# The attention half of a fused layer: x normalised on ScalarE, v split from PSUM, weight preparation in six steps, another order of the work

## What was changed

ScalarE, not VectorE, normalises x, as scale * x + offset for each tile: VectorE makes minus the mean, GpSimd the offset from it. A projected tile is copied from PSUM in two pieces by ScalarE, q and k to SBUF as they are and v rounded into its high part; v's low part is made on VectorE straight from PSUM, not on GpSimd from SBUF. The PSUM bank of a projection is therefore free after VectorE's subtraction, not after ScalarE's copy. The weight preparation is cut into six steps of VectorE's list that run in the first period; its sources lie in another buffer. The lists of all four engines are in another order (the three long ones are not shown).

```diff
     "gpsimd": [
-        ("project", -1, 1, 1), ("norm", 0, 0), ("project", -1, 1, 2), ("project", -1, 1, 3),
-        ("norm", 0, 1), ("project", 0, 0, 0), ("project", 0, 0, 1), ("project", 0, 0, 2),
-        ("project", 0, 0, 3), ("project", 0, 1, 0),
+        ("project", -4, 0, 0), ("project", -4, 0, 1), ("norm", -4, 1), ("project", -4, 0, 2),
+        ("project", -4, 0, 3), ("project", -4, 1, 0), ("project", -4, 1, 1), ("project", -4, 1, 2),
+        ("project", -4, 1, 3), ("norm", -3, 0),
...
-        qkv = [room(1) for t in range(G)]
+        qk = [room(1)[:, 0:3 * HS] for t in range(G)]
 
         wqkv_f = probs[1][:, 0, :].rearrange("p (c n) -> p c n", c=DC)
-        wo_f = probs[1][:, 1, 0:NH * D].rearrange("p (c n) -> p c n", c=NH)
-        w1_f = probs[1][:, 2, 0:DC * D].rearrange("p (c n) -> p c n", c=DC)
+        wo_f = f.first_x0[:, 0:NH, :]
+        w1_f = f.first_x0[:, NH:NH + DC, :]
...
-                        pool.wait_ge(var_ready, group + 1)
+                        pool.wait_ge(var_ready, group * 2 + 2)
                         pool.tensor_tensor(rstd[g][:], var_eps[g][:],
                                            minus_half[:].to_broadcast([P, G]),
                                            ALU.pow).then_inc(rstd_ready, 1)
+                        pool.wait_ge(rstd_ready, group + 1)
+                        at_least(pool, xn_ready, (group - GROUPS + 1) * G)
+                        pool.tensor_tensor(xn_offset[g][:], rstd[g][:], minus_mean[g][:],
+                                           ALU.mult).then_inc(offset_ready, 1)
...
-                            split_v(pool, n, i, t)
...
+                    if kind == "scale":
+                        g, = rest
+                        group = bb * GROUPS + g
+                        act.wait_ge(offset_ready, group + 1)
+
+                        at_least(act, x_turned, (group - GROUPS + 1) * DC)
+                        for t in range(G):
+                            nc.scalar.activation(xn[g][:, t, :], xt[n][:, G * g + t, :],
+                                                 ACT.Identity, bias=xn_offset[g][:, t:t + 1],
+                                                 scale=rstd[g][:, t:t + 1]).then_inc(xn_ready, 1)
+                    if kind == "prepare":
+                        act.wait_ge(wo_loaded, 16)
+                        copy(wo_hi[:], wo_f[:]).then_inc(wo_hi_ready, 1)
                     if kind == "project":
                         g, t = rest
                         tile = bb * TILES + G * g + t
                         act.wait_ge(projected, tile + 1)
 
                         at_least(act, rot_ready, tile - G + 1)
-                        at_least(act, v_ready, tile - G + 1)
-                        copy(qkv[t][:], ps[:]).then_inc(qkv_ready, 1)
+                        copy(qk[t][:], ps[:, 0:3 * HS]).then_inc(qk_copied, 1)
+                        copy(v_hi[n][:, G * g + t, :], ps[:, 3 * HS:]).then_inc(v_hi_ready, 1)
...
-            def prepare_output_and_ffn_weights():
-
-
-                dve.wait_ge(wo_hi_ready, 1)
-                low(wo_lo[:], wo_f[:], wo_hi[:]).then_inc(wo_ready, 1)
...
+            def prepare(part):
+
+                if part == 0:
+                    dve.wait_ge(wo_hi_ready, 1)
+                    low(wo_lo[:], wo_f[:], wo_hi[:]).then_inc(wo_ready, 1)
+                if part == 1:
+                    dve.wait_ge(f_loaded, 16 * len(ffn_loads))
+                    dve.wait_ge(f_consts, 2)
+                    dve.wait_ge(consts_ready, 3)
+                    dve.tensor_copy(f.w1_hi[0][:], w1_f[:]).then_inc(f_prepared, 1)
+                    dve.tensor_copy(f.b3_parts[:], f.b3_f[:]).then_inc(f_prepared, 1)
+                    dve.tensor_copy(f.ones_r[:], f.ones[:]).then_inc(f_prepared, 1)
+                if part == 2:
+                    dve.wait_ge(f_prepared, 3)
+                    dve.tensor_tensor(f.w1_lo[0][:], w1_f[:], f.w1_hi[0][:].bitcast(F32),
+                                      ALU.subtract).then_inc(f_prepared, 1)
+                    last_row = f.b3_parts[BIAS_ROWS - 1:, :]
+                    dve.tensor_tensor(last_row, f.b3_f[BIAS_ROWS - 1:, :], last_row.bitcast(F32),
+                                      ALU.subtract).then_inc(f_prepared, 1)
+                if part in (3, 4):
+                    dve.wait_ge(f_prepared, 5 + (part - 3) * DC)
+                    of = (f.w1_hi, f.w1_lo)[part - 3]
                     for k in range(DC):
-                        dve.tensor_scalar(dst[:, k, :], src[:, DC - 1 - k, :].bitcast(F32),
+                        dve.tensor_scalar(of[1][:, k, :], of[0][:, DC - 1 - k, :].bitcast(F32),
                                           f.sign[:, k:k + 1], None, ALU.mult).then_inc(f_prepared, 1)
-                for dst, src, by in ((f.b4_half, f.b4_f, 0.5), (f.gb3_half, f.gb3_f, 0.5),
-                                     (f.range_token, f.range_f, 0.3), (f.range_global, f.range_f, 0.7)):
-                    dve.tensor_scalar(dst[:], src[:], by, None, ALU.mult).then_inc(f_prepared, 1)
-
-                dve.wait_ge(f_prepared, 13)
+                if part == 5:
+                    for dst, src, by in ((f.b4_half, f.b4_f, 0.5), (f.gb3_half, f.gb3_f, 0.5),
+                                         (f.range_token, f.range_f, 0.3),
+                                         (f.range_global, f.range_f, 0.7)):
+                        dve.tensor_scalar(dst[:], src[:], by, None, ALU.mult).then_inc(f_prepared, 1)
+
+                    dve.wait_ge(f_prepared, 13)
...
+                    if kind == "prepare":
+                        prepare(*rest)
...
-                    if kind == "scale":
-                        g, = rest
-                        group = bb * GROUPS + g
-                        dve.wait_ge(rstd_ready, group + 1)
-
-                        at_least(dve, x_turned, (group - GROUPS + 1) * DC)
-                        for t in range(G):
-                            dve.tensor_scalar(xn[g][:, t, :], xt[n][:, G * g + t, :],
-                                              moments[g][:, t, 0:1], rstd[g][:, t:t + 1],
-                                              ALU.subtract, ALU.mult).then_inc(xn_ready, 1)
+                        dve.tensor_scalar(minus_mean[g][:], moments[g][:, :, 0], -1.0, None,
+                                          ALU.mult).then_inc(var_ready, 1)
...
-                        dve.wait_ge(qkv_ready, bb * TILES + i + 1)
-                        dve.tensor_copy(v_hi[n][:, i, :], qkv[t][:, 3 * HS:]).then_inc(v_hi_ready, 1)
-                        if isinstance(bb, int) and bb == g == 0:
-
-
+                        if bb == g == 0:
                             if i == 0:
                                 dve.wait_ge(tables_loaded, 32)
+                            dve.wait_ge(qk_copied, i + 1)
 
                             at_least(dve, rot_ready, i)
                             rope_cos(dve, i, t, first_cos_ready)
-                            dve.wait_ge(v_hi_ready, i + 1)
-                            split_v(dve, n, i, t)
+                        dve.wait_ge(v_hi_ready, bb * TILES + i + 1)
+                        low(v_lo[n][:, i, :], ps[:, 3 * HS:], v_hi[n][:, i, :]).then_inc(v_ready, 1)
...
-                            prepare_output_and_ffn_weights()
...
-                    return qkv_ready, bb * TILES + G * rest[0] + rest[1] + 1
+                    return v_ready, bb * TILES + G * rest[0] + rest[1] + 1
```

More of the change, by code:

```diff
@@ L56 @@
     "tensor": [
[L57 to L79, removed]
+        ("scores", 0, 0, 1), ("turn_p", -1, 3, 0), ("scores", 0, 0, 2), ("project", 0, 1, 0),
@@ new lines @@
+        ("scores", 0, 0, 3), ("turn_p", -1, 3, 1), ("turn_p", -1, 3, 2), ("project", 0, 1, 1),
+        ("project", 0, 1, 2), ("project", 0, 1, 3), ("turn_p", -1, 3, 3), ("turn_p", -1, 3, 4),
+        ("attend", -1, 3, 0), ("scores", 0, 1, 0), ("attend", -1, 3, 1), ("turn_p", -1, 3, 5),
+        ("attend", -1, 3, 2), ("attend", -1, 3, 3), ("turn_p", -1, 3, 6), ("turn_p", -1, 3, 7),
+        ("turn_p", 0, 0, 0), ("attend", -1, 3, 4), ("attend", -1, 3, 5), ("turn_p", 0, 0, 1),
+        ("scores", 0, 1, 1), ("attend", -1, 3, 6), ("scores", 0, 1, 2), ("turn_p", 0, 0, 2),
@@ new lines @@
+        ("turn_p", 0, 0, 3), ("attend", -1, 3, 7), ("attend", 0, 0, 0), ("turn_qk", 0, 1, 0),
+        ("turn_qk", 0, 1, 1), ("turn_qk", 0, 1, 2), ("scores", 0, 1, 3), ("output", -1, 1, 0),
+        ("output", -1, 1, 1), ("attend", 0, 0, 1), ("output", -1, 1, 2), ("attend", 0, 0, 2),
+        ("output", -1, 1, 3), ("attend", 0, 0, 3), ("scores", 0, 2, 0), ("scores", 0, 2, 1),
+        ("turn_p", 0, 1, 0), ("turn_p", 0, 1, 1), ("turn_p", 0, 1, 2), ("scores", 0, 2, 2),
+        ("scores", 0, 2, 3), ("turn_x", 1, 0, 0), ("turn_x", 1, 0, 1), ("scores", 0, 3, 0),
@@ new lines @@
+        ("turn_p", 0, 1, 3), ("attend", 0, 1, 0), ("attend", 0, 1, 1), ("project", 1, 0, 0),
+        ("project", 1, 0, 1), ("attend", 0, 1, 2), ("project", 1, 0, 2), ("project", 1, 0, 3),
```

(122 more changed lines are left out.)

## The computation

```python
x = x + attn(layernorm(x), Wq, Wk, Wv, Wo)   # causal, 2 query heads of 128, one shared k and v head
x = x + ffn(layernorm(x), ...)               # three cycles of a small gelu network that mixes blocks of x
...
k = apply_rope(x @ Wk.T); v = x @ Wv.T
q = apply_rope(einsum('btd,hkd->bhtk', x, Wq))
w = softmax(where(causal, einsum('bhtk,bsk->bhts', q, k) * scale, -inf))
out = einsum('bhts,bsk->bhtk', w, v) ... @ Wo.T
```

## Baseline

| what | value |
| --- | --- |
| time, median of 3 runs | 920.91 us (916.87 to 923.62) |
| span of the profiled execution | 924.4 us |
| busy in it: PE, DVE, ACT, POOL | 824.0, 716.7, 464.4, 364.5 us |
| ACT copy from PSUM of 128x512, 128x384, 128x128 | 595, 492, 278 ns |
| FFN, from about 560 us on: granted clock 660 to 924 us | 0.77 |

### Profiler output for the unedited kernel

One profiled execution on the slowest core, in us unless ns is written; L12 is line 12 of the kernel. 1 busy time (PEld: TensorE's weight loads), 2 busy tenths in 40 slices (PEclk: granted clock), 3 DMA queues, 4 the chain that ended last, 5 costly groups with the idle time before them and its releaser, 6 DMA issues. The chain is left out here.

```text
span 924.4 us, 13709 instructions
## 1 busy us (share of the span) xinstructions
PE 824.0 (89%) x4368; PEld 652.9 (71%) x4368; DVE 716.7 (78%) x1567; ACT 464.4 (50%) x1020; POOL 364.5 (39%) x377
## 2 busy tenths in 40 slices
PE   4689999999999999999999699999999999999952
PEld 3568887888888888888888467666666666666731
DVE  5779897898989979989888446967696767776575
ACT  2346565556565565656555255544454444444421
POOL 4535643465345642564430023513342333333331
PEclk9789999999999999999999899977797778777865
DMA  6000011001110111001000520000000000000001
GB/s 186 1 1 24 24 46 46 29 19 47 46 46 6 42 46 47 28 19 47 1 1 2 188 85 1 24 23 24 24 23 23 23 23 23 23 24 23 18 29 45
DMA packets 34569, 32.42 MB, mean 35 GB/s; under 512 B 3524, under 2 KB 34244, under 8 KB 34500
## 3 DMA queue, kind: packets, MB, share of 16 engines
q1 hardware_dynamic: 34500, 31.56, 10.7%
HBM read 16.88 MB, written 14.68 MB: 34 GB/s over the span
## 5 line engine op out<-in xcount | busy, mean ns | idle before, releaser
L498 ACT ACTIVATE pT_hi<-bank 128x512 fp32r<-128x512 f32 x192 | 91.2, 492 | 100.7 <-PE bank L830 91.8
L545 ACT ACTIVATE x_all<-scores_ps,neg_max 128x384 f32<-128x384 f32 (+7 forms) x128 | 94.6, 739 | 37.2 <-DVE neg_max L675 36.8
L571 DVE TENSOR_TENSOR pT_lo<-bank,pT_hi 128x512 fp32r<-128x512 f32 x192 | 100.5, 547 | 14.9 <-ACT pT_hi L498 14.9
L675 DVE TENSOR_REDUCE neg_max<-scores_ps 128x1 f32<-128x384 f32 (+7 forms) x128 | 95.9, 751 | 20.0 <-PE scores_ps L803 19.3
L830 PE MATMUL bank<-ident,x_all 128*128 128x128 f32 x576 | 91.8, 277 | 16.5 <-DVE pT_lo L571 16.2
L376 POOL TENSOR_TENSOR rope_a<-x_all,cos_sb 128x384 f32<-128x384 f32 x60 | 61.5, 1025 | 106.6 <-ACT x_all L498 102.3
L1324 PE MATMUL cycle_ps<-h,w_sb 128*128 128x512 f32 x192 | 92.4, 617 | 12.0 <-ACT h L1090 12.0
L830 PEld LDWEIGHTS bank<-ident,x_all 128*128 128x128 f32 x576 | 66.0, 141 | 28.9 <-DVE pT_lo L571 21.7
L1039 POOL TENSOR_TENSOR h_w<-h,w_sb 128x256 f32<-128x256 f32 x48 | 36.4, 759 | 119.8 <-ACT h L1104 119.8
L722 PE MATMUL oT_ps<-pT_hi,v_hi 128*128 128x512 f32 x192 | 76.9, 400 | 1.6 <-issue 1.6
L1270 PE MATMUL made_ps<-x0T_hi,w_hi 128*128 128x512 f32 x128 | 71.0, 554 | 2.7 <-DVE x0T_lo L1136 2.7
(11 more groups left out here) (132 smaller groups left out, 2177.6 us busy)
## 6 DMA issues: line engine op xcount, KB each, us to landing
x_all<-x SPq DMA_DIRECT2D x16, 512.0 KB, 4.0
out<-x_all SPq DMA_DIRECT2D x16, 512.0 KB, 2.9
x<-x_all SPq DMA_DIRECT2D x12, 512.0 KB, 2.9
x_all<-x SPq DMA_DIRECT2D x6, 1024.0 KB, 6.3
x_all<-wqkv SPq DMA_DIRECT2D x1, 512.0 KB, 5.1
sin_sb<-sin_t SPq DMA_DIRECT2D x1, 512.0 KB, 6.9
cos_sb<-cos_t SPq DMA_DIRECT2D x1, 256.0 KB, 5.7
x_all<-wo SPq DMA_DIRECT2D x1, 256.0 KB, 5.4
```

Of the source, the lines that this page charges most:

```text
L498: return nc.scalar.activation(out, in_, ACT.Copy)
L545: nc.scalar.activation(probs[u % 2][:, k, 0:keys], scores_ps[k % 2][:, 0:keys], ACT.Exp, bias=neg_max[:, u * G + k:u * G + k + 1], accum_o ...
L571: return dve.tensor_tensor(out, whole, hi.bitcast(F32), ALU.subtract)
L675: dve.tensor_reduce(neg_max[:, u * G + k:u * G + k + 1], scores_ps[k % 2][:, 0:keys], AX_X, ALU.max, negate=True).then_inc(max_ready, 1)
```

## On the chip

Run time went up by 11.8%.

The changed kernel took 1031.27 us, the kernel before 922.26 us beside it: a ratio of 1.1176, with an interval of 1.1105 to 1.1246. It is slower by about 109 us, far outside the range that was forecast. Medians hold every run of a kernel and ratios only undisturbed ones, so the two can differ by half a per cent.

The account below looks back on a forecast made before the run. TensorE was taken to bound the attention half, with the FFN untouched. Shorter waits for low parts (8 us) plus the start (3 less 1) summed to 10 us gained, for 910 us, range 898 to 922.

Parts of the forecast that it names:

- The step that failed: Attention half, steady stretches: no matmul removed, so only TensorE's idle 2.65 to 3.25 us per 68 us, at most about 18 us.
- VectorE's relief: Attention batches: VectorE relieved of about 9 us a batch, pays 2 to 3 back, a net 6.
- the 8 us that were to follow: Attention half: TensorE's waits for VectorE's low parts shrink by nearly half, about 8 us gained.
- The slower case that was named: Projections: PSUM bank held longer, 0.3 us lost on each of 64, 19 us; about 930 us; slower by over 1%: 0.12.
- The start: Wait for first rotated tiles, 8.36 us: moving scaling and weight preparation gives about 3 us, less about 1 for GpSimd's product.
- The scaling: ScalarE, each batch: eight scalings add about 3 us, by its copies of like size; 28 us to spare.

## Review

### Why the prediction was wrong

**The main cause is the new order of the lists, not the moved work.** With the work of the changed kernel untouched and eleven steps of its lists moved, the kernel took 922.31 us against 922.37 us before (0.9949, interval 0.9894 to 1.0004), where the change as it came took 1031.27 us. Eight of the steps, seven exponentials and one scaling in ScalarE's list, gave back 69 us (962.19 us); three more, two first attends on TensorE and one close on VectorE, the other 40 us.

**How the order costs it.** Each engine takes its list in order, so a step that is ready waits behind one that is not. In the changed kernel ScalarE has an exponential behind the four scalings (2.08 us) and the next behind two copies of turned probabilities, whose transposes TensorE makes only after scores that wait for the first exponential. Those exponentials started 5.9 and 8.6 us after their maxima were ready. TensorE's scores waited 54.9 us for exponentials between 100 and 508 us, nothing before the change. In the same way the first attend of a unit (one head of one group of four tiles) waits until the one accumulator bank has been read and split for the unit before: with the exponentials early it still cost 1.97, 1.10 and 1.18 us at three places of a batch. Up to the FFN the changed kernel's TensorE waited 75.5 us for exponentials and 22.3 us for the accumulator bank, about as much as the 94 us that were lost there. A batch went from 60.0 to 71.7 us, though both TensorE and VectorE had idle time to spare. The Trainium skill ("TensorE: Matmul & The Clock Gate", Step-by-step: what each phase is for) says that matmuls stay in program order and only weight loads are pulled ahead. The trace of the changed kernel agrees: while scores waited to 374.49 us, an output product whose last operand was split by 371.48 us stood behind them until 375.83 us.

**The step that failed** is the sentence that the change removes no matmul, so the steady stage can only give back TensorE's idle time. That bounds the gain, not the loss. With TensorE busy for 95% of a stretch before, a new order had little to win and, as it came out, a fifth of a batch to lose, 11.7 us of 60.0, and the order was not priced at all. The new lists showed it before any run: the second scaling directly ahead of the exponential of unit 3, and the next exponential behind the copies of turn_p, while TensorE's list asks for both exponentials earlier.

**VectorE's relief came out at its size, in part by luck, and bought nothing.** A net six us a batch were forecast, 9 of relief less 2 to 3 paid back. VectorE's busy time fell from 716.7 us before to 667.3 us in the run with eleven steps moved, 6.2 us a batch. But the 48 normalisations that were counted are those of six batches, eight in each, where seven batches (of 58 us; measured 60.0) were reckoned: by the same rows the relief is 10.4 us a batch. Against it, a small step that was not reckoned, the 128x4 addition to the variance on VectorE, went from 171 to 809 ns in the mean. TensorE's waits for the low parts of turned probabilities were to shrink by nearly half, and between 100 and 508 us they were 10.8 us before and 5.5 us in that run; but 7.4 us of waits for exponentials, of which there were none before, came in their place. TensorE's idle time there was 12.74 us before and 13.99 us in that run, so nothing was left of the 8 us that were to follow. With the lists of before and the normalisation alone moved to ScalarE, the time was 1.0001 of before.

**The slower case that was named was the wrong one, though it exists.** It had the bank of a projection held longer, for 930 us. In the changed kernel no matmul waits for v's low part between 100 and 508 us. With the lists of before and all of the moved work, TensorE did wait 41.2 us in 408 us for it, at a granted clock of 0.96 against 1.00, and the kernel took 968.07 us, 1.0417 of before; with v split through SBUF again and the scaling left on ScalarE, 930.42 us against 926.2 us, level by the ratio. So the new lists do suit the new work at the projections, and lose at the exponentials and attends.

**The start gave nothing instead of 2 us.** TensorE turned the first rotated tiles at 29.30 us, before at 28.93 us. About 3 us were to come from clearing VectorE and 1 to be lost before the first scaling. The loss came about: the first transposes of x started at 10.94 us instead of 9.60. The gain did not, since GpSimd's rotation came last: between two rotations, from 23.02 to 24.32 us, GpSimd made the reciprocal deviation and the offset of the next group, and its final addition ran from 27.93 to 29.25 us. TensorE's wait for it was 7.54 us, before 8.36.

**The scaling was a little undersized.** It was put at 3 us for eight instructions, by copies from PSUM of like size; four in a row took 2.08 us, so 4.2 us a batch. It did not matter: ScalarE had the room.

What stays open is whether the moved work is worth the half per cent that the ratio of 0.9949 suggests; its interval reaches 1.0004. Open too is what each of the three last steps gave by itself.

### What to carry to other kernels

When a change reorders lists that engines take in order, price the order first: for each step that the busiest engine waits for, look at what stands ahead of it in its producer's list, and whether any of that needs the waiting engine. While an engine's own work stays the same, its idle time bounds what a change can win, never what it can lose. Moving work and moving steps belong in separate runs, because lists fitted to one split of the work can cost several per cent with another.

### What the runs showed of the hardware that was not expected

Normalising a tile of 128x256 on ScalarE, from SBUF and with a scale and a bias for each partition, took 599 ns in the mean, against 386 ns for a copy of a 128x256 piece from PSUM on the same engine. The Trainium skill ("ScalarE: Activation LUTs", What ACT_TABLE_LOAD costs) gives 186 ns and 0.833 ns an element, and about 93 ns for each operand that is a pointer: an estimate of 186 + 213 + 2 x 93 = 585 ns from that page, and the trace agrees.

VectorE's time for the same work went with what GpSimd did. It took 1.38 us for four such tiles at the start of the kernel before (8.08 us), with GpSimd idle, and 828 ns for each in the steady stretch, so 3.3 us for four. With the new lists, the old work and the exponentials earlier, four took 3.81 us from 432.30 us on, with GpSimd at work throughout, and 1.37 us at 405.65 us, with GpSimd idle. ScalarE took 2.08 us for four. v's low part, 474 ns on GpSimd from SBUF, took 287 ns on VectorE from PSUM.
